# Cross attention's value product: the probabilities' low half against 33 columns in place of 65

**Profile.** How to read it: one execution, slowest core, us unless ns; L and a number is a source line. 1 busy time by engine, 2 the same in 40 slices (tenths; PEclk the granted TensorE clock), 3 DMA queues, 4 the chain that set the end, 5 groups by cost and what they waited for, 6 DMA issues and landing times.

```text
span 1270.8 us, 43310 instructions
## 1 busy us (share of the span) xinstructions
PE 1184.1 (93%) x19108; PEld 805.5 (63%) x19108; DVE 837.1 (66%) x1472; ACT 641.6 (50%) x942; POOL 760.8 (60%) x720
## 2 busy tenths in 40 slices
PE   4789999999999999999999999999999877679998
PEld 4456667676767676767676767576757555445554
DVE  4658686768676767777777777777777584533437
ACT  4335565656565656464746464656565544423310
POOL 1436676666667665758575757575757465453225
PEclk9799999999999999999999999999999997779999
DMA  8010101010101010110101010102020434037537
GB/s 304 2 43 2 44 8 44 10 52 17 53 17 52 17 44 17 44 42 27 49 20 51 19 52 9 45 16 61 9 64 5 131 91 78 3 107 228 171 119 232
DMA packets 39276, 76.32 MB, mean 60 GB/s; under 512 B 3906, under 2 KB 15540, under 8 KB 39092
## 3 DMA queue, kind: packets, MB, share of 16 engines
q1 hardware_dynamic: 34308, 60.20, 15.1%
q0 software_dynamic: 4784, 13.35, 3.8%
HBM read 56.90 MB, written 16.64 MB: 58 GB/s over the span
## 4 chain that ended last, share of the span: by engine, by line
PE 84%; POOL 5%; DVE 4%; issue 2%; DMA 2%; ACT 2%; another core or an unknown queue 0%; SPq 0%; POOLq 0%; ACTq 0%; DVEq 0%
PE psum L327 54%; PE psum L891 7%; PE psum L1006 7%; PE psum L991 5%; PE psum L909 2%; PE psum L868 2%; PE psum L860 1%; DMA bank<-in_L_attn_Wv 1%; PE psum L936 1%; POOL cT L692 1%; PE psum L876 1%; PE psum L824 1%; POOL w_cross_p L692 1%; DVE xT L1156 1%; POOL bank L1447 1%
## 5 line engine op out<-in xcount | busy, mean ns | idle before, releaser
L1447 POOL TENSOR_TENSOR bank<-prob,bank 128x1200 f16<-128x1200 f32 x128 | 314.8, 2470 | 199.1 <-ACT bank L1101 199.0
L1262 DVE TENSOR_REDUCE c_most<-psum 100x4 f32<-100x1444 f32 x128 | 211.5, 1653 | 14.1 <-PE psum L991 12.0
L327 PE MATMUL psum<-bank,cT 128*128 128x512 f16 (+1 forms) x864 | 198.7, 379 | 0.1
L327 PE MATMUL psum<-cT,bank 128*128 128x361 f16 x1152 | 195.3, 320 | 0.0
L1092 ACT ACTIVATE prob<-psum 128x1200 f32<-128x1200 f32 x128 | 149.8, 1171 | 79.5 <-PE psum L1006 66.9
L1101 ACT ACTIVATE bank<-prob 128x1200 f16<-128x1200 f32 x128 | 151.7, 1198 | 1.4
L327 PEld LDWEIGHTS psum<-cT,bank 128*128 128x128 f16 x1152 | 105.9, 98 | 65.0 <-DVE c_raw L1175 3.3
L1156 DVE TENSOR_TENSOR cv<-psum,cv 128x512 f16<-128x512 f32 x125 | 86.0, 688 | 87.0 <-ACT cv L1083 57.2
L327 PEld LDWEIGHTS psum<-bank,cT 128*128 128x128 f16 (+1 forms) x864 | 85.1, 101 | 88.1 <-issue 4.1
L1083 ACT ACTIVATE cv<-psum 128x512 f16<-128x512 f32 x96 | 57.3, 597 | 150.0 <-PE psum L327 148.4
L1210 DVE SCALAR_TENSOR_TENSOR bank<-psum,b_part,bank 128x361 f16<-128x361 f32 x128 | 74.4, 592 | 80.8 <-ACT bank L1069 80.8
(11 more groups left out here) (235 smaller groups left out, 1936.9 us busy)
## 6 DMA issues: line engine op xcount, KB each, us to landing
c_raw<-in_ctx SPq DMA_DIRECT2D x16, 960.0 KB
ys_scratch<-bank SPq DMA_DIRECT2D x29, 256.0 KB
bank<-in_L_ffn_expert_w SPq DMA_DIRECT2D x7, 1024.0 KB, 6.8
y_kept<-x_scratch SPq DMA_DIRECT2D x14, 256.0 KB, 3.2
x_in<-in_x SPq DMA_DIRECT2D x16, 200.0 KB
x_scratch<-x_out SPq DMA_DIRECT2D x14, 200.0 KB
xn_scratch<-y_kept SPq DMA_DIRECT2D x10, 256.0 KB, 2.8
c_raw<-in_ctx SPq DMA_DIRECT2D x16, 123.0 KB
```

The lines of the kernel that those rows point to most:

```text
L327: last = pe.matmul(out_ap, a(pa), b(pb), start=(i == 0 and j == 0), stop=(i == len(pairs) - 1 and j == 2))
L1262: dve.tensor_reduce(c_most[:, hf], score[0:L, :, 0:HC], AXIS.X, ALU.max).then_inc(max_done, 1)
L1447: pool.tensor_tensor(prob16[o % 2][:, (2 + part) * PT:(3 + part) * PT], prob[:, part], prob16[o % 2][:, part * PT:(part + 1) * PT], ALU.su ...
```

**Starting point.**

| what | value |
|---|---|
| median of 3 runs (lowest to highest) | 1262.45 us (1260.8 to 1264.01) |
| span of the profiled execution, first to last instruction | 1270.8 us |
| TensorE matmuls busy | 1184.1 us, 93% of the span |
| weight loads (PEld, beside the matmuls) | 805.5 us, 63% |
| VectorE, GpSimd, ScalarE busy | 837.1, 760.8, 641.6 us |
| TensorE busy in 300-500, 500-700, 700-900 us | 198.90, 198.90, 198.69 of 200 us |
| granted TensorE clock in these three | 1.00 of full speed |
| value product, line 891: matmuls | 3,072, of 65 columns each |

**Task.**

```python
q = (x @ q_w + q_b).reshape(B, N, H, hd).transpose(0, 2, 1, 3)
kv = (cond @ kv_w + kv_b).reshape(B, condN, 2, H, hd)
k = kv[:, :, 0].transpose(0, 2, 1, 3)
v = kv[:, :, 1].transpose(0, 2, 1, 3)
attn = jnp.einsum('bhnd,bhmd->bhnm', q * scale, k)
attn = jax.nn.softmax(attn, axis=-1)
out = jnp.einsum('bhnm,bhmd->bhnd', attn, v)
out = out.transpose(0, 2, 1, 3).reshape(B, N, C)
return out @ proj_w + proj_b
```

**Change tried.** In the values' buffer the low halves now come first, then the high halves, then the ones. The probabilities' high half still streams all 65 columns. Their low half streams only the 33 columns of the values' high half and the ones, and adds to those columns of PSUM. The product of the two low halves, which the kernel before also took in, is thereby left out.

```diff
-        cv_half = [c[:, :, :, 0:2 * DH].rearrange("k t h (p d) -> k t h p d", p=2) for c in cv]
+        cv_half = [(c[:, :, :, DH:2 * DH], c[:, :, :, 0:DH]) for c in cv]
...
-                            last = pe.matmul(f[:, c * HV:(c + 1) * HV], prob16[i % 2][0:r, at:at + P],
-                                             cv[odd][0:r, t, HT * i + c, 0:HV],
+                            last = pe.matmul(f[:, c * HV + p * DH:(c + 1) * HV], prob16[i % 2][0:r, at:at + P],
+                                             cv[odd][0:r, t, HT * i + c, p * DH:HV],
                                              start=t + p == 0, stop=t + p == CT)
...
-                op = act.activation(cv_half[not it.odd][0:r, i, :, 0], f[0:r, 0:D].rearrange("k (h d) -> k h d", h=H),
+                op = act.activation(cv_half[not it.odd][0][0:r, i], f[0:r, 0:D].rearrange("k (h d) -> k h d", h=H),
                                     ACT.Copy)
...
-                op = low(cv_half[odd_m][0:r, i, :, 1], f[0:r, 0:D].rearrange("k (h d) -> k h d", h=H),
-                         cv_half[odd_m][0:r, i, :, 0])
+                op = low(cv_half[odd_m][1][0:r, i], f[0:r, 0:D].rearrange("k (h d) -> k h d", h=H),
+                         cv_half[odd_m][0][0:r, i])
```

**Forecast.** The prediction took TensorE to bound the kernel; 4.6 ns x 1,536 saved 7 us, counted as 6 us after returning waits, giving 1256.5 us, range 1250 to 1262 us.

**After the run.** New time over old: 0.9933, so faster.

The changed kernel takes 1253.46 us (median of 5 runs, 1252.16 to 1253.65) against 1262.26 us (median of 5, 1260.8 to 1264.01) before: a ratio of 0.9933 with a 95% interval of 0.992 to 0.9947, or 8.8 us less.

The account below looks back on a forecast made before the run.

Parts of the forecast that it names:

- TensorE bounds the kernel, and the value product lies on its path: Between 300 and 900 us: TensorE busy 596.5 of 600 us; value product 11.8% of the chain of waits.
- The columns left out would not bring their share, as a floor of about 26 ns a matmul stands in the way: In the value product: a floor near 26 ns per weight load and matmul, on which 33 columns should lie.
- the 14 ns first estimated from columns alone: In the value product: short matmuls falling from 30.4 to about 16 ns, 1,536 x 14 ns, 21 us.
- A gain of 4.6 ns for each of 1,536 pairs, 7 us: In the value product: 4.6 ns saved for each of 1,536 short matmuls, 7 us, all on the chain.
- Part would come back as waits for VectorE and GpSimd, leaving 6 us: On the chain: some of 7 us returns as waits for VectorE and GpSimd, which keep their work; 6 us counted.
- A stall of the long matmul behind the short one: In the value product: long matmuls accumulating into just-written columns stall 10 ns, about 1,271 us; chance of slower 0.04.

**Why the prediction was right in direction and short in size.**

The kernel became 8.8 us faster because each of its 64 value products, which lie on TensorE's path, became 0.131 us shorter. About three fifths of that come from the short matmuls themselves, whose intervals fell from 29.2 to 25.9 ns and no further, and the rest from irregular intervals of 32 to 36 ns that went away.

**TensorE bounds the kernel, and the value product lies on its path: right.** In the middle of the run the time from one sequence to the next fell from 62.36 to 61.82 us, and the four value products in it each fell by 0.13 to 0.14 us. Sixteen times 0.54 us are 8.6 us; the runs gained 8.8 us (1262.26 to 1253.46).

**The columns left out would not bring their share, as a floor of about 26 ns a matmul stands in the way: right, and this is the main cause of the size of the gain.** 32 columns at the 14 ns first estimated from columns alone would have brought 21 us. A short matmul is followed after 25.9 ns, where a column count alone would have given about 16. With 49 columns in place of 33 the kernel took 1253.96 us, with 9 it took 1254.29 us: between 9 and 49 columns the time does not fall with the columns. With the same 33 columns but weights of 100 columns in place of 128, it took 1276.05 us, and a pair of matmuls 71.6 ns in place of 55.1. So the interval depends on the weight load, which the change left as it was, and doesn't fall with the columns streamed. Whether at 128 weight columns the load itself or a least interval of the matmul sets the 25.9 ns is not shown, as every matmul here has its own load. The Trainium skill, in "TensorE: Matmul & The Clock Gate", section "Wait — 56ns, not 53.3ns?", states that start-to-start never falls below about 25 ns however few the columns; the trace agrees for matmuls of 128 rows, with 25.0 ns between short matmuls in a row and 25.9 ns when they alternate with long ones, but not for the scores' matmuls of 32 rows, most of which start 2 to 5 ns apart. The Trainium skill, in "TensorE: Matmul & The Clock Gate", section "Weight-path perf modes — Fast Weight Load (FWL) and DoubleRow", states that the fast form of the load is for exactly 128 weight columns of a type other than float32; the run with 100 columns agrees, with 42.4 ns in place of 25.9.

**A gain of 4.6 ns for each of 1,536 pairs, 7 us: too small, and this step failed.** It took the 65-column matmul's price as a steady 30.4 ns, the mean of a group, and let only the short matmul's share of it fall. That share came as forecast, 4.5 ns (30.4 to 25.9). But the mean was made of two things: a regular interval of 29 ns, and intervals of 32 to 36 ns that came in 29% of the cases. Alternating with short matmuls, the long ones lose the second kind as well, and their mean falls to 29.2 ns. So a pair fell from 60.8 to 55.1 ns, by 5.7 ns in place of 4.6, and 1,536 x 5.7 ns = 8.8 us. From first to last start a product went from 1.433 to 1.302 us, 131 ns: of these the 23 intervals after a short matmul give 23 x 3.3 = 76 ns (29.2 to 25.9), and the rest, about 55 ns, are the irregular intervals that went. With each head's long matmuls put in a row, six and then six short ones, the irregular interval came back in each row of six (34.3 ns on average in the sixth place) and the product took 1.321 us; with only the layout changed and 65 columns everywhere the kernel took 1260.54 us, a ratio of 0.9993 to before. So it is the alternation with short neighbours that takes them away, and not the place of the data. What makes them in the first place is not settled; the sixth place is also the block of 82 rows in place of 128.

**Part would come back as waits for VectorE and GpSimd, leaving 6 us: wrong.** TensorE's waits between 300 and 900 us are 4.7 us after against 3.3 us before, and the turn shortened by as much as its value products did. The other engines had enough slack: in the same stretch GpSimd's waits for ScalarE were 110.1 us before and 110.0 after, and ScalarE's waits for the scores' matmuls 31.0 and 28.8 us.

**A stall of the long matmul behind the short one: it did not come.** The interval after a short matmul, 25.9 ns, is the shorter of the two; the one after a long matmul is 29.2 ns.

The forecast of 1256.5 us was 3.0 us too high. Both misses, the pair's gain and the waits, lay on that side.

**What to carry to other kernels.**

A matmul that loads fresh weights has a price that its columns don't lower below some count: here 25 to 28 ns, from 49 columns down. Before columns are cut, read the interval between starts of the narrowest group that the trace already holds, and count as gain only what lies above it. An average interval hides irregular ones: look at the single starts, since a change that relieves them gains in the neighbours too. Weights padded to 128 columns can be cheaper than the 100 that are needed: here by 16.5 ns a matmul. Whether fewer weight loads would lower the price further was not tried.

**What the runs showed that was not expected.**

- Float16 matmuls of 65 columns, each with its own 128-column load, are followed after 29 ns, but after 32 to 36 ns in 29% of the cases; alternating with matmuls of 9, 33 or 49 columns they are followed after 29.2 ns on average.
- With 9 columns in place of 33 the interval after the short matmul rose from 25.9 to 28.0 ns; fewer columns were slightly slower.
- Float16 matmuls with a load of 100 weight columns came later than those with 128: 16.5 ns more for the pair, 25 us for the kernel. With 8 columns streamed, in the kernel before, it was 46 to 47 ns against 25.
